# Four graph layers on one core: layer 2's bias on GpSimd, the last pair's y and norm on VectorE, three pairs by graph, new orders

## The diff under test

Layer 2's negative bias (minus mean times rstd) is no longer one VectorE operation: ScalarE writes minus the mean, and GpSimd multiplies it by rstd. For pair 31 alone, layer 3's norm runs on VectorE in place of GpSimd, and y is one VectorE operation for each graph in place of a ScalarE scaling and a GpSimd addition. Pairs 29, 30 and 31 run graph by graph from layer 1 on, and layer 0 is whole for all pairs; before, pairs 30 and 31 were halved in all layers. The products have other PSUM banks, and all engines' lists have another order, with other waits and other places and numbers of filler matmuls. The diff is cut to its core; the written-out lists of start and end, which are reordered too, are left out, as are the loops of the other engines.

```diff
-HALVED = (30, 31)
+HALVED = (29, 30, 31)
...
-STEADY_FROM, STEADY_TO = 9, 25
+STEADY_FROM, STEADY_TO = 11, 24
...
+def stored(p):
+    return 16 * (p // 2 + 1 + sum(h <= p and (p - h) % 2 == 0 for h in HALVED))
...
-        keyq = psum[:, 7].rearrange("p (c n) -> p c n", c=C)
-        val0 = psum[:, 5:7]
-        score0 = psum[:, 7, 0:G * N]
-        mix0 = psum[:, 0:2]
-        turn1 = psum[:, 0].rearrange("p (c n) -> p c n", c=C)
-        hop2 = psum[:, 5:7]
-        sjrow = psum[:, 2, 0:G * N]
-        transT = psum[:, 6, 0:G * N]
+        keyq = psum[:, 0].rearrange("p (c n) -> p c n", c=C)
+        val0 = psum[:, 6:8]
+        score0 = psum[:, 5, 0:G * N]
+        mix0 = psum[:, 1:3]
+        turn1 = psum[:, 1].rearrange("p (c n) -> p c n", c=C)
+        hop2 = psum[:, 6:8]
+        sjrow = psum[:, 5, 0:G * N]
+        transT = psum[:, 0, 0:G * N]
...
-        wh1row = psum[:, 1, 0:G * N]
-        mixh = psum[:, 3].rearrange("p (c n) -> p c n", c=C)
+        wh1row = psum[:, 5, 0:G * N]
+        mixh = psum[:, 5].rearrange("p (c n) -> p c n", c=C)
...
-        turn3 = psum[:, 7].rearrange("p (c n) -> p c n", c=C)
-        vqk = psum[:, 5:7]
-        adjk = psum[:, 0, 0:G * ATT].rearrange("p (j d) -> p j d", j=G)
-        w3row = psum[:, 7, 0:G * N]
+        turn3 = psum[:, 0].rearrange("p (c n) -> p c n", c=C)
+        vqk = psum[:, 6:8]
+        adjk = psum[:, 6, 0:G * ATT].rearrange("p (j d) -> p j d", j=G)
+        w3row = psum[:, 5, 0:G * N]
...
             def do_store(p, half=None):
...
-                sync.wait_ge(s_out, passed(p, half))
+                if p < 31:
+                    sync.wait_ge(s_out, passed(p, half))
+                if half is not None and p >= 31:
+                    sync.wait_ge(s_outv, p - 30 + (half == 1))
...
# GpSimd
+            def do_nbias2(p, half=None):
+                s = p % 2
+                g = chosen(half, 1)
+                pool.wait_ge(s_rstd2, passed(p, half))
+                pool.wait_ge(s_negmean2, passed(p, half))
+                last = pool.tensor_tensor(nbias2[:, s, g], negmean2[:, s, g], rstd2[:, s, g], ALU.mult)
+                last.then_inc(s_nbias2, 1)
...
# ScalarE
+            def do_negmean2(p, half=None):
+                s = p % 2
+                g = chosen(half, 1)
+                act.wait_ge(s_aggr2, passed(p, half))
+                last = act.activation(negmean2[:, s, g], moments2[:, s, g, 0], ACT.Copy, scale=-1.0)
+                last.then_inc(s_negmean2, 1)
...
# VectorE
-            def do_nbias2(p, half=None):
-                s = p % 2
-                g = chosen(half, 1)
-                vec.wait_ge(s_rstd2, passed(p, half))
-                last = vec.scalar_tensor_tensor(nbias2[:, s, g], moments2[:, s, g, 0], -1.0, rstd2[:, s, g], ALU.mult, ALU.mult)
-                last.then_inc(s_nbias2, 1)
...
+            def do_norm3v_0(p):
+                s = p % 2
+                vec.wait_ge(s_rstd3, passed(p, 0))
+                last = vec.tensor_scalar(normed3[:, s, 0], x3[:, s, 0], moments3[:, s, 0, 0:1], rstd3[:, s, 0:1],
+                                         ALU.subtract, ALU.mult)
+                last.then_inc(s_norm3v_0, 1)
...
+            def do_outv(p, half=None):
+                s = p % 2
+                if half == 0:
+                    vec.wait_ge(s_store[s], stored(p - 2))
+                if half is not None:
+                    vec.wait_ge(s_soft3, passed(p, half))
+                for j in graphs(half):
+                    last = vec.scalar_tensor_tensor(y[:, s, j], vqk_sb[:, s, j, 0:D], w3col_sb[:, s, j:j + 1], x3[:, s, j],
+                                                    ALU.mult, ALU.add)
+                last.then_inc(s_outv, 1)
...
# TensorE, the loop of the middle
             for k in range(STEADY_FROM, STEADY_TO):
+                do_hop10_lo(k - 5)
                 do_hop1_t(k - 5)
+                do_hop2_hi(k - 4)
                 do_wh1row(k - 6)
-                do_hop2_hi(k - 4)
                 do_hop2_lo(k - 4)
-                do_turn3_0(k - 7, free=s_exp3, count=k - 7)
+                do_turn3_0(k - 7)
+                do_mix0(k - 3, free=s_h0, count=k - 1)
                 do_turn3_1(k - 7)
                 do_hop0_t(k - 5)
-                do_mix0(k - 3)
+                do_sjrow(k - 4)
                 do_vqk_hi(k - 7, free=s_hop2_rest, count=k - 3)
-                do_keyq_hi(k - 2, free=s_lo3, count=k - 6)
-                do_sjrow(k - 4, free=s_h0, count=k - 1)
                 do_vqk_lo(k - 7)
+                do_keyq_hi(k - 2)
+                do_mixh(k - 6)
                 do_keyq_lo(k - 2)
-                do_mixh(k - 6)
-                do_adjk(k - 7, free=s_x1, count=k - 2)
-                do_val0_hi(k - 2)
-                do_val0_lo(k - 2)
+                do_turn0_0(k - 1, free=s_x1, count=k - 2)
+                do_adjk(k - 7)
+                do_turn0_1(k - 1)
                 do_v2_hi(k - 6)
                 do_v2_lo(k - 6)
-                do_score0(k - 2)
-                do_turn0_0(k - 1)
-                do_turn0_1(k - 1)
+                do_val0_hi(k - 2, free=s_w3, count=k - 6)
+                do_w3row(k - 7)
+                do_val0_lo(k - 2)
                 do_hop10_hi(k - 4)
-                do_transT(k - 4, free=s_val0_out, count=k - 1)
-                do_w3row(k - 7, free=s_exp0, count=k - 1)
-                do_turn1_0(k - 3)
+                do_transT(k - 4)
+                do_score0(k - 2, free=s_exp3, count=k - 6)
+                do_turn1_0(k - 3, free=s_elu_pos, count=k - 5)
                 do_turn1_1(k - 3)
-                do_hop10_lo(k - 4)
```

More of the change, by code:

```diff
@@ L702, in _ @@
             do_norm1_1(5)
-            do_norm0_0(7)
+            do_rstd3(2)
+            do_norm3_1(2)
+            do_norm3_0(2)
             do_att0(6)
+            do_norm0_0(8)
+            do_norm0_1(8)
+            do_rstd2(4)
+            do_out(1)
+            do_rstd1(6)
+            do_nbias2(4)
+            do_norm1_0(6)
+            do_norm1_1(6)
+            do_rstd3(3)
+            do_norm3_1(3)
+            do_norm3_0(3)
+            do_att0(7)
+            do_xb(8)
+            do_rstd2(5)
+            do_rstd0(9)
+            do_norm0_0(9)
+            do_out(2)
+            do_norm0_1(9)
+            do_nbias2(5)
+            do_xb(9)
+            do_rstd1(7)
+            do_norm1_0(7)
+            do_norm1_1(7)
             for k in range(STEADY_FROM, STEADY_TO):
+                do_att0(k - 3)
                 do_rstd3(k - 7)
@@ L974, in do_hop2_cols @@
                 g = chosen(half, 1)
-                if half is None and p == 0:
-                    act.wait_ge(s_sij_halved, p + 1)
                 act.wait_ge(s_hop2_lo, passed(p, half))
@@ L1019, in do_hop_seed @@
                     act.wait_ge(s_constants_v, 2)
-                if half is None and p == 0:
-                    act.wait_ge(s_seed_out, p + 1)
                 if free is not None:
@@ L1168, in _ @@
+            do_trans(0)
+            do_transT_up(0)
+            do_negmean1(1)
+            do_kbias(2)
+            do_exp0(2)
+            do_hop1_up(0)
+            do_val0_out(2)
+            do_hi1(1)
+            do_keyq_out(3)
+            do_h0(3)
+            do_negmean0(4)
             do_hop2_cols(1)
             do_hop2_up(1)
-            do_keyq_out(3)
             do_leaky1(1)
             do_exp1(1)
+            do_hop_seed(1, free=s_x2, count=1)
+            do_negmean2(0)
+            do_negmean0(5)
@@ L1258, in _ @@
-            do_hi0(7)
+            do_hop2_cols(5)
+            do_hop2_up(5)
+            do_hi3(2)
+            do_leaky2(3)
+            do_leaky1(5)
+            do_exp2(3)
+            do_att2(3)
+            do_exp1(5)
+            do_vqk_out(2)
+            do_mixh_up(3)
+            do_scaled3(1)
+            do_hop_seed(5)
+            do_trans(5)
+            do_elu_exp(3)
+            do_exp3(2)
+            do_negmean2(4)
+            do_negmean1(6)
+            do_keyq_out(7)
+            do_hi0(8)
@@ new lines, in _ @@
+            do_h2(4)
+            do_kbias(7)
+            do_transT_up(5)
+            do_expcol3(2)
+            do_negmean3(3)
+            do_val0_out(7)
+            do_hi1(6)
+            do_exp0(7)
+            do_h0(8)
+            do_hop1_up(5)
+            do_leaky2(4)
+            do_hop2_cols(6)
+            do_hop2_up(6)
+            do_hi3(3)
+            do_leaky1(6)
+            do_exp1(6)
+            do_exp2(4)
+            do_scaled3(2)
+            do_att2(4)
+            do_vqk_out(3)
@@ L1259, in _ @@
+            do_mixh_up(4)
+            do_negmean0(9)
+            do_negmean2(5)
+            do_keyq_out(8)
+            do_hop_seed(6)
+            do_trans(6)
+            do_elu_exp(4)
+            do_negmean1(7)
+            do_transT_up(6)
+            do_hi0(9)
+            do_exp3(3)
+            do_expcol3(3)
+            do_h2(5)
+            do_kbias(8)
+            do_val0_out(8)
```

(315 more changed lines are left out.)

2684 lines of the change are left out of this document (1346 added, 1338 removed).

## The program it belongs to

```python
def _layernorm(x, axis=-1, eps=1e-05):
    m = jnp.mean(x, axis=axis, keepdims=True)
    v = jnp.var(x, axis=axis, keepdims=True)
    return (x - m) / jnp.sqrt(v + eps)

def reference(x, adj, ...):            # x (64,128,256), adj (64,128,128), float32
    def _L0_gnn_ref(x, adj, Wq_w, Wq_b, Wk_w, Wk_b, Wv_w, Wv_b):
        query = jnp.einsum('bnd,od->bno', x, Wq_w) + Wq_b
        keyt = jnp.einsum('bnd,od->bno', x, Wk_w) + Wk_b
        value = jnp.einsum('bnd,od->bno', x, Wv_w) + Wv_b
        weight = adj * jnp.exp(jnp.einsum('bqd,bkd->bqk', query, keyt))
        weight = weight / jnp.sum(weight, axis=2, keepdims=True)
        return jnp.einsum('bqk,bkd->bqd', weight, value)

    def _L1_gnn_ref(X, A, Wv, bv, aw, ab, Wk, bk):
        Xw = X @ Wv + bv
        sj, si = Xw @ aw[:d, 0], Xw @ aw[d:, 0]
        e = jax.nn.leaky_relu(sj[:, None, :] + si[:, :, None] + ab[0], negative_slope=0.2)
        alpha_matrix = A * jnp.exp(e)
        transition = alpha_matrix / (jnp.sum(alpha_matrix, axis=-1, keepdims=True) + 1e-12)
        H, Xk = 0, X
        for k in range(3):
            H = H + Xk @ Wk[k] + bk[k]
            Xk = jnp.einsum('bij,bjd->bid', transition, Xk)
        return jax.nn.relu(H)

    def _L2_gnn_ref(hidden_state, adjacent_matrix, W, a):
        Wh = jnp.einsum('bsi,io->bso', hidden_state, W)
        e = jax.nn.leaky_relu(Wh @ a[:256] + jnp.swapaxes(Wh @ a[256:], 1, 2), negative_slope=0.2)
        attention = jax.nn.softmax(jnp.where(adjacent_matrix > 0.5, e, -9e15), axis=1)
        return jax.nn.elu(jnp.einsum('bst,bto->bso', attention, Wh))

    def _L3_gnn_ref(x, adj_matrix, W_qk, W_v):
        q, k = jnp.split(jnp.einsum('bnd,ed->bne', x, W_qk), 2, axis=-1)
        v = jnp.einsum('bnd,ed->bne', x, W_v)
        scores = jnp.einsum('bnd,bmd->bnm', q, k) / 64 ** 0.5
        w = jax.nn.softmax(jnp.sum(scores * adj_matrix, axis=-1, keepdims=True), axis=1)
        return w * v
    for layer in (L0, L1, L2, L3):     # shortened: the four calls have their own weights
        h = jnp.maximum(_layernorm(x, axis=-1), 0.0)
        x = x + layer(h, adj, ...)
    return x
```

## Where the time went without the edit

| | before |
|---|---|
| time, median of 3 runs | 601.34 us (601.29 to 601.41) |
| the profiled execution | 601.33 us, span 599.5 us |
| TensorE matmul busy | 586.3 us (98%), 4199 instructions |
| VectorE busy | 519.1 us (87%), 1990 instructions |
| ScalarE busy | 490.0 us (82%), 1423 instructions |
| GpSimd busy | 317.4 us (53%), 438 instructions |
| chain that ended last | TensorE 85%, VectorE 6%, issue 3%, GpSimd 3%, ScalarE 2% |

### One profiled run, no edit

How to read it: one execution, slowest core, us unless ns; L and a number is a source line. 1 busy time by engine, 2 the same in 40 slices (tenths; PEclk the granted TensorE clock), 3 DMA queues, 4 the chain that set the end, 5 groups by cost and what they waited for, 6 DMA issues and landing times.

```text
span 599.5 us, 13176 instructions
## 1 busy us (share of the span) xinstructions
PE 586.3 (98%) x4199; PEld 547.5 (91%) x4199; DVE 519.1 (87%) x1990; ACT 490.0 (82%) x1423; POOL 317.4 (53%) x438
## 2 busy tenths in 40 slices
PE   8999999999999999999999999999999999999996
PEld 7899898999999999999999999999899999997874
DVE  4789898899899888999998899899989899788884
ACT  3678788888888888888888888798878888888875
POOL 4655537545555465555545545554665453644443
PEclk9999999999999999999999999999999999999998
DMA  6411012111111222111111211111121111110011
GB/s 218 134 55 45 14 40 63 62 58 41 63 40 52 62 62 62 37 63 54 37 63 62 63 40 59 54 48 51 45 81 52 40 34 35 45 37 28 26 46 35
DMA packets 25056, 33.10 MB, mean 55 GB/s; under 512 B 2838, under 2 KB 16028, under 8 KB 24988
## 3 DMA queue, kind: packets, MB, share of 16 engines
q1 hardware_dynamic: 24988, 32.27, 17.1%
HBM read 23.87 MB, written 8.39 MB: 54 GB/s over the span
## 4 chain that ended last, share of the span: by engine, by line
PE 85%; DVE 6%; issue 3%; POOL 3%; ACT 2%; DMA 1%; POOLq 0%; SPq 0%; DVEq 0%
PE psum L62 51%; PE psum L1688 7%; PE psum L1826 4%; PE psum L1923 4%; PE psum L1816 4%; PE psum L1984 2%; PE psum L1844 1%; PE psum L1758 1%; PE psum L1959 1%; PE psum L1950 1%; PE psum L1767 1%; PE psum L1913 1%; PE psum L1835 1%; PE psum L1868 1%; PE psum L1877 1%
## 5 line engine op out<-in xcount | busy, mean ns | idle before, releaser
L62 PE MATMUL psum<-w_hi,h_hi 128*128 128x258 f32 (+2 forms) x512 | 168.5, 344 | 0.4 <-ACT psum L1024 0.3
L62 PE MATMUL psum<-w_lo,h_hi 128*128 128x258 f32 (+2 forms) x512 | 158.4, 325 | 0.0
L62 PE MATMUL psum<-w_hi,h_lo 128*128 128x258 f32 (+2 forms) x512 | 110.3, 335 | 0.0
L62 PEld LDWEIGHTS psum<-w_hi,h_hi 128*128 128x128 f32 x512 | 96.6, 189 | 6.4 <-ACT h_hi L1091 0.7
L62 PEld LDWEIGHTS psum<-w_lo,h_hi 128*128 128x128 f32 x512 | 96.7, 189 | 4.7
L62 PEld LDWEIGHTS psum<-w_hi,h_lo 128*128 128x128 f32 x512 | 78.3, 189 | 3.0
L604 POOL TENSOR_TENSOR rstd<-vareps,minus_half 128x2 f32<-128x2 f32 (+1 forms) x34 | 24.2, 712 | 65.3 <-DVE vareps L2815 65.2
L574 POOL TENSOR_TENSOR xb<-x,value_bias 128x512 f32<-128x512 f32 (+1 forms) x34 | 41.6, 1223 | 27.8 <-DVE x L2711 27.8
L634 POOL TENSOR_TENSOR y<-y,w_all 128x512 f32<-128x512 f32 (+1 forms) x34 | 41.8, 1231 | 25.5 <-ACT y L1123 25.5
L2830 DVE SCALAR_TENSOR_TENSOR w_setup<-h,attention_rows 128x256 f32<-128x256 f32 x128 | 50.2, 445 | 0.7 <-ACT h L1038 0.5
L581 POOL TENSOR_TENSOR rstd<-vareps,minus_half 128x2 f32<-128x2 f32 (+1 forms) x34 | 27.1, 799 | 39.7 <-DVE vareps L2734 39.6
(11 more groups left out here) (189 smaller groups left out, 1942.1 us busy)
## 6 DMA issues: line engine op xcount, KB each, us to landing
x<-x_in SPq DMA_DIRECT2D x32, 256.0 KB, 2.7
adjT<-adjT_in SPq DMA_DIRECT2D x64, 128.0 KB, 2.1
y_out<-y SPq DMA_DIRECT2D x30, 256.0 KB, 2.3
adj<-adj_in SPq DMA_DIRECT2D x32, 128.0 KB, 2.8
w_all<-weights_in SPq DMA_DIRECT2D x1, 770.0 KB, 6.9
w_all<-weights_in SPq DMA_DIRECT2D x1, 640.0 KB, 7.5
w_setup<-setup_in SPq DMA_DIRECT2D x1, 517.0 KB, 5.2
w_setup<-setup_in SPq DMA_DIRECT2D x1, 514.0 KB, 5.0
```

The source lines that it names most:

```text
L62: last = pe.matmul(out, a, b, start=(start and n == 0), stop=(stop and n == len(steps) - 1), skip_group_check=seeded)
```

## On the chip

Change in run time: +0.66%.

| | before | after |
|---|---|---|
| time, median | 601.37 us (601.29 to 601.41) | 605.27 us (604.64 to 606.18) |
| span of the profiled execution | 599.5 us | 603.0 us |

The ratio after to before is 1.0066, with a 95% interval of 1.0054 to 1.0079: the change made the kernel slower by 3.9 us.

What follows compares the result with a forecast made beforehand. The prediction took TensorE to bound the middle, with about 17 us of its time lost at the end. Its terms, -1.4 - 0.2 + 0.4 - 1.4 = -2.6 us, gave 598.7 us, range 594.0 to 603.5.

Steps and rivals of the forecast that it cites:

- the sum: Whole kernel: last pair's y -1.4, its norm -0.2, negative bias +0.4, new end -1.4, together -2.6 us.
- A new order can gain nothing in the middle, it can only lose.: Middle: TensorE runs a pair's matmuls without a gap, 17.35 us; the change removes none, so no gain is possible.
- the rival: Middle: less cover for mixh, five products in one PSUM bank; 6 us added, 604.7 us; chance of slower 0.22.
- The last pair's y: End: one VectorE operation per graph replaces ScalarE's scaling (0.41 us) and GpSimd's addition (1.44 us); 1.4 us saved.
- its norm: End: the last pair's layer 3 norm, 0.57 us on GpSimd, moves to VectorE; perhaps 0.2 us saved.
- The merged row of 1.44 us: End: profile row read as GpSimd adding both graphs of the last pair's y, used for the 1.4 us saving.
- The negative bias on GpSimd: Layer 2: a second small GpSimd operation, like rstd's 0.71 us, where VectorE needed less; 0.4 us lost.
- Three pairs by graph: End: pair 29 by graphs fills holes at 540 to 580 us; the new end gives an estimated 1.4 us.

## Review

### Why the prediction was wrong

I forecast 598.7 us, with 594.0 to 603.5, and faster as the likeliest; the kernel took 605.27 us.

The main cause is the loop of the middle. Each of its 13 turns takes 17.63 us in place of 17.35. In the profiled runs, whose spans differ by 3.5 us, these turns lose 3.5 us; the start loses 2.1 us more, and the end wins 2.1 us back. In the new lists GpSimd's product of layer 0's attention and the adjacency runs while VectorE makes layer 2's dot products; one of these is held and takes 0.95 us in place of 0.42, layer 1's lower h, behind it in VectorE's list, comes as much later, and TensorE waits 0.2 us for it and 0.1 us more for VectorE's rest of the hop (a step of layer 1) that this h goes into. With that GpSimd product cut to 2 of 128 columns in the loop the turn is 17.31 us and the kernel takes 601.86 us, 1.0002 of the time before (0.9992 to 1.0012). With all work kept and the product put behind layer 3's norms the turn is 17.44 us and the kernel takes 602.81 us.

The step that failed is a term that the sum did not have: it put what the new order loses in the loop and at the start at nothing, and 3.5 us and 2.1 us were measured. Its terms for the last pair and the negative bias were wrong as well, but smaller. Step by step:

- "A new order can gain nothing in the middle, it can only lose." Right, and it lost. But the sum had no term for the loss; it stood only in the rival, the way in which the kernel might become slower.
- The rival forecast that VectorE and ScalarE come 0.25 us late in each of 24 turns, and 604.7 us. Measured were 0.28 us a turn and 605.27 us. VectorE did come late, but not by the new PSUM banks or the shorter cover of layer 2's mixed h, which stayed as they were when the loop's time came back: it was held by GpSimd. That the total came so near is in part luck, since the loss ran in 13 turns and not in 24, and the start lost the rest.
- The start was left out of the sum. It lost 2.1 us by pair 3 in the profiled run. Part of it is TensorE's clock: behind twelve one-column products and a wait of 0.7 us 0.66 of full speed was granted on the mean from 10 to 15 us, where the kernel before, with fillers ahead and a wait of 0.3 us, had 1.00. With fillers put there, on top of the moved attention product, the time fell from 602.81 to 601.89 us. The clock also varies from run to run: with the GpSimd product cut to 2 columns, the one run of ten with a mean granted clock of 0.999 took 599.46 us, and the six at 0.994 took 601.80 to 602.31 us. The remainder is not settled: with x of the first pair loaded ahead of the setup weights again, the kernel still took 605.30 us, since then the weights came late.
- The last pair's y was to save 1.4 us and its norm 0.2 us. With these two alone the kernel before took 601.14 us, 0.9998 of its time (0.9988 to 1.0007). The merged row of 1.44 us was two operations, but not pair 31's two graphs: the first belonged to pair 30 and the second to pair 31's first graph, and the last graph's addition came after them, alone, with 0.72 us. From the softmax's factor to the last y 0.84 us are saved, but 0.53 us are lost on the way to the last dot of layer 3, with the norm that waits on VectorE behind other steps, and 0.24 us ahead of the factor, which stands behind the first graph's y.
- The negative bias on GpSimd was to cost 0.4 us, as if it took 0.7 us like rstd (one over the standard deviation, also on GpSimd). It takes 0.2 us, and alone in the middle of the kernel before it gave 600.99 us, 0.9994 (0.9985 to 1.0003).
- Three pairs by graph were to give 1.4 us. By the traces the part behind the loop wins 2.1 us: 0.7 us from pair 31's dot of layer 3 on, and 1.4 us ahead of it. That this meets the estimate does not show that the estimate was right, as order, norm and fillers changed in the same part, and of these only norm and y were run alone.

That VectorE's operation is held is told in the Trainium skill, page "SBUF — State Buffer", sections "Who interferes with whom" and "Summary: rules for kernel authors": a VectorE instruction with two SBUF inputs contends with a GpSimd instruction that reads SBUF, and the second one to issue blocks until the first has finished. The trace agrees for the attention product: all 16 dot products that began during it were held, by 8.5 us in all. It differs for rstd, which reads SBUF as well: of 37 dot products that began during one, none was held, not even the 14 whose rstd had begun outside any dot product.

Beside rstd and the norms it was rather GpSimd that took longer. The 17 two-element rstd that began within a dot product and had another begin during them took 0.79 to 0.88 us, where 0.69 is the usual time. GpSimd's norms in the same position took 0.90 to 1.22 us in place of 0.55, while of the 16 dot products that began during a norm 3 were held, by 0.2 us each.

### What to carry to other kernels

Where one engine runs without a gap, a new order of all engines is judged first by what it can lose there: compare the period of one turn, and look at the weight loads' idle time, since the matmul rows stay at 100% over waits of 0.2 us. In this kernel a VectorE operation with both inputs in SBUF took 0.53 us longer when it began during GpSimd's attention product (128x256, two inputs), and 1.1 us longer when it began during the y addition (128x512). So leave that much room ahead of the step that the bound engine waits for, or put the GpSimd operation elsewhere: behind the norms, the attention product held none of the loop's dot products. Moving a held operation away is worth nothing when nobody waits for it, and a serial saving at the end is read from the last operation alone, not from a merged row.

### What the hardware did that I had not expected

- GpSimd operations differ in whether they hold VectorE. In the kernels before and after, the dot products that began during an attention product were all held (3 of 3 and 16 of 16), those that began during a norm seldom (7 of 25 and 3 of 16), and those that began during rstd, which raises one or two elements a partition to a power and takes 0.55 to 0.7 us, never (0 of 43 and 0 of 37). Layer 2's negative bias was held in all 17 cases in which it began during the y addition, by 18.5 us in all, and this showed nowhere in the time.
- A two-element multiplication takes 0.20 us on GpSimd, the two-element power 0.7 us.
- At the start, behind small products and a wait of TensorE, the granted clock was 0.66 on the mean of the stretch from 10 to 15 us, with 0.50 to 0.51 (the lower level, 1.2 GHz) from 11 to 14 us; with filler products ahead of it, it was 1.00.
